# State-space layers without mask products, a first norm from one set of moments, and decays made a unit ahead

### Which function is being tuned?

```python
def _layernorm(x, axis=-1, eps=1e-05):
    m = jnp.mean(x, axis=axis, keepdims=True)
    v = jnp.var(x, axis=axis, keepdims=True)
    return (x - m) / jnp.sqrt(v + eps)
...
        def _rms(x, w, eps=EPS):
            return x * jax.lax.rsqrt(jnp.mean(x * x, axis=-1, keepdims=True) + eps) * w
...
            xn = _rms(x, norm_w)
            proj = xn @ in_proj_w.T
...
                dA = jnp.exp(A * dt_t)[..., None, None]
                h = dA * h + B_t[..., :, None] * x_t[..., None, :]
                y_t = jnp.einsum('bhnp,bhn->bhp', h, C_t) + D_param[None, :, None] * x_t
...
            return x + out * RES_MULT
```

### What does the change do?

The mask products with the identity go from both layers. In the first, ScalarE clips the negated logarithms at zero with Relu into SBUF and takes the exponential in a second pass, in place; the products' PSUM is free after the first pass. The mask is applied once per batch instead, to the matrix of B C products. In block 3's layer VectorE takes two minima with the mask in PSUM, and TensorE makes the decays of unit j+1 after the head products of unit j, ahead of the outputs of unit j-1.

The first norm takes statistics once: the second root's variance is worked out from the first's moments, x is scaled once by the product of both roots, and the residual gets its first normalized term later, from VectorE in the layer. x comes in two halves, the input weights in seven pieces with semaphores of their own, and the constants during the norm.

```diff
+def normalize_rms(nc, g, loads, late, ones_in, residual):
     res, xn, xT = g["res"], g["xn"], g["xT"]
+    H = NT // 2
     with Stage(nc, f"ln{g['stage']}") as st:
         stats = st.sbuf("stats", [P, NT, 6])
         mv = st.sbuf("mv", [P, NT, 2])
+        var = st.sbuf("var", [P, 2, NT])
+        logv = st.sbuf("logv", [P, 2, NT])
+        y = st.sbuf("y", [P, 2, 2, NT])
+        w = st.sbuf("w", [P, 2, NT])
+        norm_w = st.sbuf("norm_w", [P, KT])
+        pt = st.psum("pt", [P, B, KT, 512])
+        (loaded, v_chain, var_ready, log_done, root, xn_ready, transposed) = st.sem(
+            "loaded", "v_chain", "var_ready", "log_done", "root", "xn_ready", "transposed")
         with st.block() as block:
             @block.sync
             def _(sp):
+                sp.dma_start(norm_w[:, :], g["in"]["norm_w"]).then_inc(loaded, 16)
+                for to, of, sem in late[:2]:
+                    sp.dma_start(to, of).then_inc(sem, 16)
                 for to, of in loads:
+                    sp.dma_start(to, of).then_inc(loaded, 16)
+                for to, of, sem in late[2:]:
+                    sp.dma_start(to, of).then_inc(sem, 16)
+                sp.wait_ge(loaded, 16 * (1 + len(loads)))
             @block.vector
             def _(dve):
                 link = in_order(dve, v_chain)
+                nc.vector.memset(ones_in[0], 1.0)
+                for h in range(2):
+                    dve.wait_ge(g["x_in"][h], 16)
+                    for t in range(h * H, (h + 1) * H):
+                        last = nc.vector.bn_stats(stats[:, t, :], res[:, t, :])
+                link(last)
+                for t in range(NT):
+                    last = nc.vector.bn_aggr(mv[:, t, :], stats[:, t, :])
+                link(last)
+                nc.vector.tensor_scalar(var[:, 0, :], mv[:, :, 1], LN_EPS, None, ALU.add).then_inc(var_ready, 1)
+                for n in range(2):
+                    dve.wait_ge(root, n + 1)
+                    v, r = var[:, n, :], y[:, n, 0, :]
+                    link(nc.vector.tensor_tensor(w[:, 0, :], v, r, ALU.mult))
+                    link(nc.vector.scalar_tensor_tensor(out=w[:, 1, :], in0=w[:, 0, :], scalar=-0.5, in1=r,
+                                                        op0=ALU.mult, op1=ALU.mult))
+                    link(nc.vector.scalar_tensor_tensor(out=y[:, n, 1, :], in0=w[:, 1, :], scalar=1.5, in1=r,
+                                                        op0=ALU.add, op1=ALU.mult))
+                    if n == 0:
+                        first = y[:, 0, 1, :]
+                        link(nc.vector.tensor_tensor(w[:, 0, :], mv[:, :, 1], first, ALU.mult))
+                        link(nc.vector.tensor_tensor(w[:, 1, :], w[:, 0, :], first, ALU.mult))
+                        nc.vector.tensor_scalar(var[:, 1, :], w[:, 1, :], LN_EPS, None, ALU.add).then_inc(var_ready, 1)
+                        nc.vector.scalar_tensor_tensor(out=residual[:, 1, :], in0=mv[:, :, 0], scalar=-1.0,
+                                                       in1=first, op0=ALU.mult, op1=ALU.mult)
+                        nc.vector.tensor_scalar(residual[:, 0, :], first, 1.0, None, ALU.add)
                     else:
+                        link(nc.vector.tensor_tensor(y[:, 1, 0, :], y[:, 0, 1, :], y[:, 1, 1, :], ALU.mult))
                 for t in range(NT):
+                    nc.vector.tensor_scalar(xn[:, t, :], res[:, t, :], mv[:, t, 0:1], y[:, 1, 0, t:t + 1],
                                             ALU.subtract, ALU.mult).then_inc(xn_ready, 1)
+                dve.wait_ge(loaded, 16 * (1 + len(loads)))
+                for b in range(0, B, 2):
                     dve.wait_ge(transposed, b + 1)
+                    for k in range(KT):
+                        nc.vector.tensor_scalar(xT[:, k, b, :], pt[:, b, k, 0:S], norm_w[:, k:k + 1], None, ALU.mult)
...
             def _(act):
                 nc.scalar.preload_act_table_set(EXP_LN)
+                to = ones_in[1]
+                nc.scalar.copy(to, g["ones"][0:to.shape[0], None, :].broadcast_to([to.shape[0], to.shape[1], S]))
+                for n in range(2):
+                    act.wait_ge(var_ready, n + 1)
+                    nc.scalar.activation(logv[:, n, :], var[:, n, :], ACT.Ln).then_inc(log_done, 1)
+                    act.wait_ge(log_done, n + 1)
+                    nc.scalar.activation(y[:, n, 0, :], logv[:, n, :], ACT.Exp, scale=-0.5).then_inc(root, 1)
+                act.wait_ge(loaded, 16 * (1 + len(loads)))
+                for b in range(1, B, 2):
+                    act.wait_ge(transposed, b + 1)
+                    for k in range(KT):
+                        nc.scalar.activation(xT[:, k, b, :], pt[:, b, k, 0:S], ACT.Copy, scale=norm_w[:, k:k + 1])
...
+        residual = wst.sbuf("residual", [P, 2, NT])
+        w_sems = [nc.alloc_semaphore(f"l0_w{c}", num=SEM_CHUNK + c) for c in range(len(L0_CHUNKS))]
+        late = [(w_in[:, :, 2 * L0_I:], I["l0_w_in"][:, :, 2 * L0_I:], w_sems[0])]
+        for c, js in enumerate(L0_CHUNKS):
+            for c0 in (L0_I, 0):
+                cols = slice(c0 + js[0] * P, c0 + (js[-1] + 1) * P)
+                late.append((w_in[:, :, cols], I["l0_w_in"][:, :, cols], w_sems[c]))
+        normalize_rms(nc, g, [(heads[:, :], I["l0_heads"]), (chan[:, :, :], I["l0_chan"]), (pick[:, :], I["l0_pick"]),
+                              (g["identb"][:, :], I["identb"]), (g["maskT"][:, :], I["maskT"]),
+                              (g["mask"][:, :], I["mask"])],
+                      late, [rows[:, slot, :, :] for slot in range(2) for rows in (rowsL, rowsR)], residual)
...
+                    if n == FIRST:
+                        pe.wait_ge(w_sems[0], 16 * 3)
+                    for c in range(1, len(L0_CHUNKS)):
+                        if n == L0_CHUNKS[c][0]:
+                            pe.wait_ge(w_sems[c], 16 * 2)
...
-                            pe.wait_ge(dec_done, u)
+                            pe.wait_ge(clipped, u)
                             pe.wait_ge(ec_done, u)
                             pe.wait_ge(hc_done, u)
                         heads2 = (2 * j, 2 * j + 1)
...
                         pairs = [(pd[:, e, :], row3(left, h, L0_G, 6), row3(right, h, L0_G, 6))
                                  for e, h in enumerate(heads2)]
                         for out, lhs, rhs in pairs:
-                            nc.tensor.matmul(out[:, 0:S], lhs[:, 0:P], rhs, start=True, stop=False)
+                            nc.tensor.matmul(out[:, 0:S], lhs[:, 0:P], rhs, start=True, stop=True)
                         for out, lhs, rhs in pairs:
-                            nc.tensor.matmul(out[:, S:SC], lhs[:, P:S], rhs[:, P:S], start=False, stop=False)
+                            last = nc.tensor.matmul(out[:, S:SC], lhs[:, P:S], rhs[:, P:S], start=True, stop=True)
+                        last.then_inc(pd_done, 1)
                         two = slice(64 * (j % 2), 64 * (j % 2) + 35)
                         nc.tensor.matmul(ph[:, 0:S], pick[two, :], right[two, j // 2, :], start=True, stop=True)
-                        for out, lhs, rhs in pairs:
-                            last = nc.tensor.matmul(out[:, 0:SC].rearrange("p (n c) -> p n c", c=P)[:, 0:3:2, :],
-                                                    identb[:, :], maskT[:, None, :].broadcast_to([P, 2, P]),
-                                                    start=False, stop=True)
-                        last.then_inc(pd_done, 1)
...
-                        nc.scalar.activation(dec[:, u % 2, :, :], pd[:, :, 0:SC], ACT.Exp).then_inc(dec_done, 1)
+                        nc.scalar.activation(dec[:, u % 2, :, :], pd[:, :, 0:SC], ACT.Relu, scale=-1.0
+                                             ).then_inc(clipped, 1)
                         act.wait_ge(ph_done, u + 1)
                         nc.scalar.activation(ec[:, u % 2, :], ph[:, 0:S], ACT.Exp).then_inc(ec_done, 1)
+                        act.wait_ge(clipped, u + 1)
+                        nc.scalar.activation(dec[:, u % 2, :, :], dec[:, u % 2, :, :], ACT.Exp, scale=-1.0
+                                             ).then_inc(dec_done, 1)
...
+                for t in range(NT):
+                    last = nc.vector.tensor_scalar(res[:, t, :], res[:, t, :], residual[:, 0, t:t + 1],
+                                                   residual[:, 1, t:t + 1], ALU.mult, ALU.add)
+                link(last)
...
+                        dve.wait_ge(dec_done, v + 1)
                         if jv == 0:
                             dve.wait_ge(pt_read, m3_ready(bv))
+                            now = m3[:, bv % 2, :].rearrange("p (n c) -> p n c", c=P)[:, 0:3:2, :]
+                            link(nc.vector.scalar_tensor_tensor(
+                                out=now, in0=maskT[:, None, :].broadcast_to([P, 2, P]), scalar=-1.0, in1=now,
+                                op0=ALU.is_ge, op1=ALU.mult))
...
```

(103 more changed lines are left out.)

### Where does the old version spend its time?

One profiled execution on the slowest core, in us unless ns is written; L12 is line 12 of the kernel. 1 busy time (PEld: TensorE's weight loads), 2 busy tenths in 40 slices (PEclk: granted clock), 3 DMA queues, 4 the chain that ended last, 5 costly groups with the idle time before them and its releaser, 6 DMA issues. The chain is left out here.

```text
span 2535.2 us, 35114 instructions
## 1 busy us (share of the span) xinstructions
PE 2045.8 (81%) x11641; PEld 1329.4 (52%) x11657; DVE 1725.2 (68%) x3778; ACT 1306.5 (52%) x2539; POOL 421.0 (17%) x591
## 2 busy tenths in 40 slices
PE   4999999986676676775877796496999999967978
PEld 3676767664333333552654353364766666633545
DVE  5887888774999998745886783764525253467834
ACT  4666666654898987354333365523433333352641
POOL 1332333321111110102531000201101010110000
PEclk9999999997777866796877698598999999986989
DMA  5000000002111101403301200050000000033000
GB/s 203 1 3 1 3 1 3 1 11 89 44 57 57 57 1 34 140 5 69 67 7 45 74 3 18 22 219 2 1 2 0 2 0 2 1 89 85 20 36 17
DMA packets 60207, 94.55 MB, mean 37 GB/s; under 512 B 9275, under 2 KB 47755, under 8 KB 57463
## 3 DMA queue, kind: packets, MB, share of 16 engines
q1 hardware_dynamic: 56780, 87.81, 11.3%
q0 software_dynamic: 1728, 4.22, 0.7%
q10 hardware_dynamic: 1536, 0.49, 0.1%
HBM read 80.53 MB, written 10.49 MB: 36 GB/s over the span
## 5 line engine op out<-in xcount | busy, mean ns | idle before, releaser
L1235 DVE SCALAR_TENSOR_TENSOR moe_acc<-moee_eo,moe_wsel,moe_acc 128x256 f32<-128x256 bf16 x512 | 226.6, 515 | 0.6
L762 DVE SCALAR_TENSOR_TENSOR l_acc<-l_px,l0w_chan,l_acc 128x253 f32<-128x253 f32 (+2 forms) x288 | 137.7, 478 | 98.2 <-POOL l_acc L730 97.6
L1140 PE MATMUL moee_po<-moee_db,moee_hb 96*128 96x256 bf16 (+1 forms) x768 | 135.8, 345 | 23.5 <-ACT moee_eo L1167 18.5
L1167 ACT CAST moee_eo<-moee_po 128x512 bf16<-128x512 f32 x256 | 133.1, 595 | 38.7 <-PE moee_po L1140 36.8
L1125 PE MATMUL moee_pu<-moe_xb,moee_wb 128*128 128x512 bf16 x192 | 70.8, 508 | 78.8 <-DVE moee_ub L1224 78.8
L1140 PEld LDWEIGHTS moee_po<-moee_db,moee_hb 96*128 96x128 bf16 (+1 forms) x768 | 91.4, 121 | 74.2 <-ACT moee_eo L1167 23.9
L3019 DVE SCALAR_TENSOR_TENSOR l3b_sz<-l3b_sig,l3b_pz 128x256 f32<-128x256 f32 x48 | 20.2, 422 | 144.5 <-ACT l3b_sig L2997 144.5
L351 PE MATMUL ln_pt<-ident,xn 128*128 128x128 f32 x176 | 40.6, 424 | 94.7 <-DVE xn L282 94.7
L1669 ACT ACTIVATE l3xa_ex<-l3xa_pS 128x512 f32<-128x512 f32 x128 | 74.0, 605 | 75.4 <-PE l3xa_pS L1582 71.0
L502 PE MATMUL l_pz<-xT,l0w_w_in 128*128 128x256 f32 x384 | 110.4, 411 | 2.4 <-DVE l_sz L801 2.4
L1669 ACT ACTIVATE l2a_ex<-l2a_pS 128x512 f32<-128x512 f32 x128 | 74.0, 605 | 71.9 <-PE l2a_pS L1582 67.3
(11 more groups left out here) (617 smaller groups left out, 5552.2 us busy)
## 6 DMA issues: line engine op xcount, KB each, us to landing
moe_wf<-in_moe_up SPq DMA_DIRECT2D x48, 256.0 KB, 3.1
l3w_w_in<-in_l_w_in SPq DMA_DIRECT2D x1, 8224.0 KB, 26.4
m1b_bc<-bc_rows SPq DMA_DIRECT2D x16, 512.0 KB, 6.4
l0w_w_in<-in_l_w_in SPq DMA_DIRECT2D x1, 6448.0 KB
moe_df<-in_moe_down SPq DMA_DIRECT2D x48, 128.0 KB, 3.2
l_qs<-parts_q SPq DMA_DIRECT2D x36, 128.0 KB
l0w_w_out<-in_l_w_out SPq DMA_DIRECT2D x1, 3072.0 KB
parts_q<-l_pieces SPq DMA_DIRECT2D x16, 192.0 KB, 2.5
```

What stands on the lines that cost most here:

```text
L762: nc.vector.scalar_tensor_tensor(out=a, in0=px[:, 0:S - (L0_CONV - 1 - c)], scalar=w, in1=a, op0=ALU.mult, op1=ALU.add).then_inc(tap_done, 1)
L1140: last = nc.tensor.matmul(po[:, t, :], hb[rows, j % H, t * P:(t + 1) * P], db[rows, j % H, :], start=(n == 0), stop=(n == len(parts) - 1))
L1167: nc.scalar.copy(eo[:, e % 2, 2 * q:2 * q + 2, :], po[:, 2 * q:2 * q + 2, :]).then_inc(o_read, 1)
L1235: last = nc.vector.scalar_tensor_tensor(out=acc[:, t, :], in0=eo[:, e % 2, t, :], scalar=wsel[:, t, e:e + 1], in1=acc[:, t, :], op0=ALU.mu ...
```

### How fast was the old version?

| | us |
|---|---|
| time, median of 3 runs | 2530.12 |
| lowest and highest | 2527.42, 2534.83 |
| profiled execution | 2537.09 |
| its span in the profile | 2535.2 |
| busy: TensorE, VectorE, ScalarE, GpSimd | 2045.8, 1725.2, 1306.5, 421.0 |
| mean granted TensorE clock, share of full speed | 0.863 |

### Faster or slower?

New time over old: 0.9847, so faster.

The changed kernel took 2488.26 us, the median of 4 runs (2483.46 to 2495.18); the kernel before took 2528.77 us beside it (2517.93 to 2534.83). The ratio is 0.9847, 95% interval 0.9804 to 0.9889. The medians differ by 40.5 us, and the interval allows a gain of 28 to 50.

The account below looks back on a forecast made before the run. The prediction took TensorE to set the pace in both state-space layers. Its terms, 20 + 15 + 12 = 47 us saved, gave 2483 us; it predicted 2484 us, 2468 to 2504 in 8 of 10 cases.

Parts of the forecast that it names:

- The mask products' 0.23 us a unit: In both state-space layers: the two mask products hold TensorE for 0.23 us a unit, all given back without them.
- ScalarE's second pass should fit: First layer: a second ScalarE pass of 0.82 us should fit its idle 1.04 us ahead of one operation per unit.
- The 2 us allowed for batch changes: First layer: the second pass costs a little where ScalarE also loads tables, so 20 us was counted instead of 22.
- 20 us for the first layer: First state-space layer: dropping the mask products gives back 96 x 0.23 = 22 us, counted as 20.
- 15 us for block 3's layer: Block 3's state-space layer, bound by TensorE: dropping the mask products gives the same 0.23 us in 64 units, 15 us.
- a way to hide the minima: Block 3's layer: with decays made a unit ahead, VectorE's two minima, about 0.42 us each, should finish before ScalarE takes them.
- 12 us for the start: Start, 21.9 us from statistics to products: second round shrinks to 8 columns, statistics no longer await constants; 12 us saved.
- The weights in pieces: Start: as the input weights come in pieces, their transfer should not hold the first units; no size given.
- The rival: First layer: second pass lengthens 96 units by 0.59 us, other layer gives nothing, 2575 us; slower had chance 0.03.

### Why was the prediction right in its total and wrong in two of its terms?

The prediction was 2484 us (2468 to 2504), and the kernel took 2488.26 us: right in direction and range. The expected gain of 47 us was a sum of three terms: 20 us in the first layer, 15 in block 3's, 12 at the start. The traces have 9.6, 20.6 and 10.9. Two terms missed, in opposite directions, so that the total came so close is in part luck.

**The main cause.** TensorE sets the pace in both state-space layers (before, its products were busy 495 of 505.5 us in the first), and the change takes time from it in every unit, by dropping the mask products and, in block 3's layer, by the new place of the decays: 5.05 to 4.92 us in 96 units of the first layer, 5.27 to 4.94 us in 64 units of block 3's. With the shorter first norm, that gives 9.6 + 20.6 + 10.9 = 41.1 us in the traces, where the medians differ by 40.5 us.

**The mask products' 0.23 us a unit: the step that failed.** The prediction took the time from the first mask product to the next product as what would come back. In both layers only 0.13 us came back. While the mask products ran, TensorE had been loading the f32 weights of the next product, a load that began 0.11 us ahead of that product; behind the short bf16 products that are left, load and product begin together. In the first layer the next product's median duration rose from 382 to 483 ns. With that product, which is of the layer's initial state, moved behind the transposes its load leads by 0.11 us, the median is 382 ns again, the unit is 4.72 us, and the kernel took 2464.05 us. In block 3's layer, with the decays put back in their old place and the mask products still dropped, the unit was 5.14 us, again 0.13 under 5.27. So 0.10 us of each 0.23 went to a load that now stands in the open.

The Trainium skill, in "TensorE: Matmul & The Clock Gate", section "Architectural detail: the array is 16× 32×32, not 1× 128×128", says that TensorE's queue can pull weight loads ahead of products in flight. The trace agrees: behind f32 products a load leads its product by 0.22 us (the gate's, at 1771.30 and 1771.52 us). The same page of the Trainium skill, in "Weight-path perf modes — Fast Weight Load (FWL) and DoubleRow", says that the fast weight load is on for 128 weights of a type other than FP32. The rows agree that the types differ: the median load of 128x128 took 190 ns in f32 (the gate's weights) and 97 to 98 ns in bf16 (the mask's).

**ScalarE's second pass should fit: right, though in another place.** The prediction saw the room in ScalarE's idle 1.04 us ahead of one operation. That idle time is still there; the pass, 0.86 us, took up a wait of 0.89 us ahead of the gate's operation. With the pass left out the unit stayed at 4.92 us. The 2 us allowed for batch changes are no more than the units there differ by anyway: the same unit took 8.37 us at a granted clock of 0.60 and 7.00 us at 0.76, within one execution of the changed kernel.

**20 us for the first layer: 9.6 measured.** By regular units it is 96 x 0.13 = 12.5 us. Another 2.2 us were lost as the pipeline filled. The windows from the layer's beginning to its first gated output, before, after, and with the state's product moved behind the transposes (PE, PEld, DVE, ACT and POOL busy us, granted clock, DMA share, GB/s):

```profile
29.90:61.80 31.90, 24.85 (x96) 15.21 (x97) 14.65 (x35) 16.24 (x36) 6.18 (x16) 0.84 0.41 153
```

```profile
18.97:53.10 34.13, 27.30 (x91) 16.32 (x91) 18.02 (x45) 18.21 (x39) 6.59 (x16) 0.60 0.50 200
```

```profile
18.95:48.90 29.95, 21.48 (x91) 13.68 (x91) 17.88 (x44) 17.93 (x39) 6.83 (x16) 0.77 0.57 228
```

The mean granted clock was 0.60 after the change against 0.84 before, between levels of 1.2 and 2.4 GHz (0.50 and 1.00 in the rows). The mean alone does not order the runs: with the decays of block 3's layer back in their old place, and the first layer as after the change, the stretch took 35.1 us at a mean of 0.76, with the upper level to about 33 us, ahead of the units, and the lower one from there to 50. What does order the stretches in all five traces is when the clock reached the upper level for good in them, counted from the layer's first product: after 19 us (state's product moved), 24 (before), 29 (after the change), 30 (second pass left out) and 31 us (decays back), with stretches of 30.0, 31.9, 34.1, 34.8 and 35.1 us. The faster start did not fix this, as the shortest stretch has it too. No run changed the clock alone, so this cause is read from the traces.

**15 us for block 3's layer: 20.6 measured.** The prediction saw in the decays' new place, a unit ahead and behind the head products, only a way to hide the minima. It is worth more than the dropped mask products: 0.20 of the 0.33 us a unit. From the start of the B and C projections to the next product are 1.83 us when the gate's f32 product follows and 1.93 when the bf16 decays do; and behind the head products the decays do not leave the gate's 128-column f32 load in the open, which costs the other 0.10 us in the old place (the gate's product holds TensorE for 0.96 us there, 0.86 in the new place). That VectorE's minima with the mask, which stand there for the mask products, would be hidden was right: they end 0.09 us before ScalarE takes them, and even in the old place, where ScalarE waits 0.49 us for them, TensorE waits for no one.

**12 us for the start: 10.9 measured.** The mechanism was right and the size a little off: the norm's second round keeps its root and refinement on 8 columns, so that 6.55 us pass from the start of the statistics to that of the scaling. The weights in pieces did not hold the first units, as foreseen: TensorE names no wait for a transfer from 19 to 520 us. No run tried the start by itself, so its 10.9 us are read from the trace.

**The rival** of a slower kernel, in which ScalarE's second pass lengthens every unit of the first layer (2575 us in all), did not occur: without the pass the unit is no shorter.

### What carries over to other kernels?

What a product on TensorE gives back when it goes is the change in the time between the starts of the products around it, and that includes the load that the removed product hid: look at how far each load of weights leads its product before counting. Where bf16 and f32 products alternate, the order among them can be worth as much as their number; with the same products in another order a unit here fell from 4.92 to 4.72 us. Work moved from the engine that sets the pace to engines with slack cost nothing that these runs could tell: the second pass and the minima left TensorE's pace as it was, and VectorE and ScalarE were busy 85 us longer in all.

### What did the runs show of the hardware that was not expected?

- Two transposes of f32 held TensorE for 0.31 us when a bf16 product followed and for 0.22 when an f32 product did; the projections of B and C for 1.93 against 1.83 us. A change from f32 to bf16 cost about 0.1 us on TensorE each time in these places, with no wait for another engine. In the same places the bf16 load, 0.09 us long, begins with its product, where an f32 load leads its product by 0.11 or 0.22 us; so this too may be a load in the open, which no run here takes apart from the change of type.
- The time that TensorE's clock takes to reach the upper level differs between executions of the same work: in the filling of the first layer, with the same kernel code up to its end, 29 and 31 us after the layer's first product, in stretches of 34.1 and 35.1 us.
- At a batch change TensorE waits 2.7 us, and the unit behind it follows the clock: in the kernel before, 8.58 us at a granted clock of 0.60 behind one such wait and 5.50 us at 1.00 behind the next; after the change, 8.37 us at 0.60 and 7.00 us at 0.76.
